# First attention: far rows stored ready for use, constants stored from two queues, margins cleared by VectorE

### Which function is being tuned?

```python
q, k, v = (h @ W + b for each of Wq, Wk, Wv)      # (2, 16, 1024, 8)
pos_k, pos_q = rel_embeddings @ Wk + bk, rel_embeddings @ Wq + bq
scores = q @ k.T / sqrt(3 * 8)
scores += gather(q @ pos_k.T, bucket(i - j)) / sqrt(3 * 8)
scores += gather(k @ pos_q.T, bucket(i - j)).T / sqrt(3 * 8)
ctx = softmax(scores) @ v
x = x + layernorm(ctx @ Wo + bo + h) * ln_scale + ln_bias
```

### Which lines change?

The far rows of kp and km are stored twice in DRAM, below each other, so that one load fetches all 18 of them; those of kx are stored in a buffer of their own (kxf), already cut to the columns in use. Each head has 9 loads of operands in place of 12. The preparation has 24 stores of far rows in place of 8, and 26 of constants in place of 10, of which SyncE's queue issues 13 and ScalarE's 13. In the second stage VectorE clears tb, qb, kb, q and the margins of pwin, GpSimd only v and the corners of cwin; the first head's band operands are loaded as soon as three buffers are clear.

```diff
--- before.py
+++ after.py
@@ -243,17 +243,18 @@
         qh = st.dram("qh", (G, STACK, SEQ), BF16)
         qf = st.dram("qf", (G, FARROWS, SEQ), BF16)
         kh = st.dram("kh", (G, STACK, SEQ), BF16)
-        kf = st.dram("kf", (2, G, FARROWS, SEQ), BF16)
+        kf = st.dram("kf", (2, G, 2 * FARROWS, SEQ), BF16)
+        kxf = st.dram("kxf", (G, 2 * FARROWS, SEQ // 2), BF16)
         tab = st.dram("tab", (G, STACK, 2 * P), BF16)
 
         SKEW = P * (2 * P + 1)
         win = st.dram("win", (2, 2, QT, SKEW))
-        attn_a_prepare(nc, x, d, cst, xn, vh, qh, qf, kh, kf, tab, win, inv_scale)
-        attn_a_heads(nc, cst, ctx, vh, qh, qf, kh, kf, tab, win)
+        attn_a_prepare(nc, x, d, cst, xn, vh, qh, qf, kh, kf, kxf, tab, win, inv_scale)
+        attn_a_heads(nc, cst, ctx, vh, qh, qf, kh, kf, kxf, tab, win)
         attn_a_finish(nc, x, d, cst, xn, ctx)
 
 
-def attn_a_prepare(nc, x, d, cst, xn, vh, qh, qf, kh, kf, tab, win, inv_scale):
+def attn_a_prepare(nc, x, d, cst, xn, vh, qh, qf, kh, kf, kxf, tab, win, inv_scale):
     ident = cst["ident"]
     with stage(nc, "ap") as st:
         xT = st.sb("xT", [D, TOK])
@@ -292,7 +293,20 @@
         t_done = st.sem("t_done")
         split_done, high_done, mid_done = st.sem("split_done"), st.sem("high_done"), st.sem("mid_done")
         fsplit, fhigh, fmid = st.sem("fsplit"), st.sem("fhigh"), st.sem("fmid")
-        stored = st.sem("stored")
+        stored, constants = st.sem("stored"), st.sem("constants")
+
+        def store_constants(eng, b):
+
+            eng.wait_ge(filled, 3)
+            gs = slice(b * HEADS, (b + 1) * HEADS)
+            eng.dma_start(qf[gs, 6:9, :], ones[:]).then_inc(constants, 16)
+            for half in range(2):
+                r = half * FARROWS
+                for sign in range(2):
+                    for rows, src in ((slice(r, r + 3), (ones, zeros)[sign]), (slice(r + 3, r + 6), (zeros, ones)[sign])):
+                        eng.dma_start(kf[sign, gs, rows, :], src[:]).then_inc(constants, 16)
+                        if sign != half:
+                            eng.dma_start(kxf[gs, rows, :], src[:, :, 0:SEQ // 2]).then_inc(constants, 16)
 
         def load(sp):
             for name in ("Wq", "Wk", "Wv"):
@@ -311,14 +325,7 @@
                 for side in range(2):
                     flat = win[slot, side].rearrange("t (p c) -> p t c", p=P)
                     sp.dma_start(flat, zwin[:, 0:QT * 257].rearrange("p (t c) -> p t c", t=QT)).then_inc(stored, 16)
-            for b in range(BATCH):
-                gs = slice(b * HEADS, (b + 1) * HEADS)
-                sp.dma_start(qf[gs, 6:9, :], ones[:]).then_inc(stored, 16)
-                sp.dma_start(kf[0, gs, 0:3, :], ones[:]).then_inc(stored, 16)
-                sp.dma_start(kf[0, gs, 3:6, :], zeros[:]).then_inc(stored, 16)
-                sp.dma_start(kf[1, gs, 0:3, :], zeros[:]).then_inc(stored, 16)
-                sp.dma_start(kf[1, gs, 3:6, :], ones[:]).then_inc(stored, 16)
-
+            store_constants(sp, 1)
         def fill(pool):
             pool.memset(zwin[:], 0.0).then_inc(filled, 1)
             pool.memset(ones[:], 1.0).then_inc(filled, 1)
@@ -335,7 +342,7 @@
             @block.sync
             def _(sp):
                 load(sp)
-                n = 4 + 5 * BATCH
+                n = 4
 
                 sp.wait_ge(t_done, 4)
                 for side, order in ((0, K_PARTS), (1, Q_PARTS)):
@@ -357,8 +364,16 @@
                     gs, ts = slice(b * HEADS, (b + 1) * HEADS), slice(b * SEQ, (b + 1) * SEQ)
                     for sign in range(2):
                         sp.dma_start(qf[gs, 3 * sign:3 * sign + 3, :], far_parts[sign * HEADS:(sign + 1) * HEADS, :, ts]).then_inc(stored, 16)
-                        sp.dma_start(kf[sign, gs, 6:9, :], far_parts[(2 + sign) * HEADS:(3 + sign) * HEADS, :, ts]).then_inc(stored, 16)
-                        n += 2
+                        far_k = far_parts[(2 + sign) * HEADS:(3 + sign) * HEADS, :, ts]
+                        for half in range(2):
+                            rows = slice(half * FARROWS + 6, half * FARROWS + 9)
+                            sp.dma_start(kf[sign, gs, rows, :], far_k).then_inc(stored, 16)
+                        own = slice((1 - sign) * FARROWS + 6, (1 - sign) * FARROWS + 9)
+                        for part in range(3):
+                            sp.dma_start(kxf[gs, own][:, part].rearrange("g (t c) -> g t c", t=QT),
+                                         far_k[:, part].rearrange("g (t h c) -> g t h c", t=QT, h=2)[:, :, 0, :]).then_inc(stored, 16)
+                        n += 6
+                sp.wait_ge(constants, 16 * 13 * BATCH)
                 sp.wait_ge(stored, 16 * n)
 
             @block.tensor
@@ -456,6 +471,7 @@
                 ln.norm.scalar(act)
                 for c in range(NCH):
                     ln.keep(act, c)
+                store_constants(act, 0)
                 act.wait_ge(evac, 8)
                 for i in range(2):
                     act.activation(parts[:, i, 0, :], val[:, i, :], ACT.Copy).then_inc(high_done, 1)
@@ -490,7 +506,7 @@
         eng.wait_ge(sem, value)
 
 
-def attn_a_heads(nc, cst, ctx, vh, qh, qf, kh, kf, tab, win):
+def attn_a_heads(nc, cst, ctx, vh, qh, qf, kh, kf, kxf, tab, win):
     ident = cst["ident"]
     G = BATCH * HEADS
     NSTEP = 2 * QT
@@ -535,7 +551,7 @@
         base_done, window_added = st.sem("base_done"), st.sem("window_added")
         max_ready, probs_ready = st.sem("max_ready"), st.sem("probs_ready")
         probs_turned, kept_a, kept_v = st.sem("probs_turned"), st.sem("kept_a"), st.sem("kept_v")
-        corners = st.sem("corners")
+        corners, margins = st.sem("corners"), st.sem("margins")
         v_clear, v_placed = st.sem("v_clear"), st.sem("v_placed")
         pv_done, out_kept, gathered = st.sem("pv_done"), st.sem("out_kept"), st.sem("gathered")
         rinv_ready, ctx_kept = st.sem("rinv_ready"), st.sem("ctx_kept")
@@ -560,18 +576,16 @@
 
                 def load_head(g, par):
 
+                    far = slice(STACK, KROWS)
                     upper, lower = slice(STACK, STACK + FARROWS), slice(STACK + FARROWS, KROWS)
                     halves = lambda a: a.rearrange("r (t h c) -> r t h c", t=QT, h=2)
                     q_far, q_rows = halves(qf[g]), q_s[:, par, :]
-                    for dst, src in ((q_s[0:STACK, par, :], qh[g]), (kp_s[0:STACK, par, :], kh[g]),
+                    for dst, src in ((q_s[0:STACK, par, :], qh[g]), (kp_s[0:STACK, par, :], kh[g]), (km_s[0:STACK, par, :], kh[g]),
                                      (halves(q_rows[upper])[:, :, 0, :], q_far[:, :, 0, :]),
                                      (halves(q_rows[lower])[:, :, 1, :], q_far[:, :, 1, :]),
-                                     (kp_s[upper, par, :], kf[0, g]), (kp_s[lower, par, :], kf[0, g]),
-                                     (km_s[0:STACK, par, :], kh[g]), (km_s[upper, par, :], kf[1, g]),
-                                     (km_s[lower, par, :], kf[1, g]),
                                      (kx_s[0:STACK, par], halves(kh[g])[:, :, 0, :]),
-                                     (kx_s[upper, par], halves(kf[1, g])[:, :, 0, :]),
-                                     (kx_s[lower, par], halves(kf[0, g])[:, :, 0, :])):
+                                     (kp_s[far, par, :], kf[0, g]), (km_s[far, par, :], kf[1, g]),
+                                     (kx_s[far, par].rearrange("r t c -> r (t c)"), kxf[g])):
                         sp.dma_start(dst, src).then_inc(base_ops[par], 16)
 
                 def window_trip(g, par):
@@ -598,13 +612,14 @@
                         load_head(g1, 1 - par)
                         window_trip(g1, 1 - par)
 
+                sp.wait_ge(ops_clear, 3)
+                load_band(0, 0)
                 sp.dma_start(masks[:, 0, :], cst["mask_c"]).then_inc(mask_loaded, 16)
                 sp.dma_start(masks[:, 1, :], cst["mask_p"]).then_inc(mask_loaded, 16)
                 sp.dma_start(gather[:], cst["gather8"]).then_inc(mask_loaded, 16)
                 sp.wait_ge(ops_clear, 4)
-                load_band(0, 0)
+                load_head(0, 0)
                 load_band(1, 1)
-                load_head(0, 0)
                 window_trip(0, 0)
                 passes(sp, run)
 
@@ -674,7 +689,7 @@
                         n, par, t = NSTEP * i + s, s // QT, s % QT
                         more = not (last and par == 1)
                         if t == 0:
-                            pe.wait_ge(base_ops[par], 192 * (i + 1))
+                            pe.wait_ge(base_ops[par], 144 * (i + 1))
                         if t in (0, PAIRS - 1):
                             pe.wait_ge(win_loaded[par][t // (PAIRS - 1)], 64 * (i + 1))
                         if not (first and s < 2):
@@ -694,13 +709,13 @@
                             pe.wait_ge(band_raw, PAIRS * (2 * i + par + 1) + t)
                             band_tiles(t, 1 - par)
 
```

(20 more changed lines are left out.)

### What did one profiled run look like?

How to read it: one execution, slowest core, us unless ns; L and a number is a source line. 1 busy time by engine, 2 the same in 40 slices (tenths; PEclk the granted TensorE clock), 3 DMA queues, 4 the chain that set the end, 5 groups by cost and what they waited for, 6 DMA issues and landing times. The chain is left out here.

```text
span 3221.7 us, 64736 instructions
## 1 busy us (share of the span) xinstructions
PE 2512.5 (78%) x22782; PEld 1629.4 (51%) x22782; DVE 2095.0 (65%) x3613; ACT 1544.0 (48%) x2590; POOL 900.4 (28%) x1319
## 2 busy tenths in 40 slices
PE   2799999889947967966877777756888888867667
PEld 1577777677724734745635535522333333235445
DVE  4578788778867647648786466556565666644554
ACT  1566666566635435436744344322444444443443
POOL 2433343333326026010052143102222222221121
PEclk7799999999978988978988888876777777778989
DMA  7555555555412002000020011032111111100000
GB/s 192 126 131 135 133 133 131 130 132 138 116 36 49 8 25 50 7 12 1 3 60 23 14 42 27 14 126 75 40 40 40 40 40 40 40 15 5 9 12 21
DMA packets 250811, 194.01 MB, mean 60 GB/s; under 512 B 64308, under 2 KB 216456, under 8 KB 248616
## 3 DMA queue, kind: packets, MB, share of 16 engines
q1 hardware_dynamic: 250664, 192.02, 23.3%
HBM read 112.69 MB, written 60.24 MB: 54 GB/s over the span
## 5 line engine op out<-in xcount | busy, mean ns | idle before, releaser
L2316 ACT ACTIVATE dh_probT<-dh_tt 128x1024 f32<-128x1024 f32 x288 | 291.4, 1028 | 369.4 <-PE dh_tt L2088 369.4
L748 DVE TENSOR_REDUCE ah_negmax<-ah_scores 128x1 f32<-128x1024 f32 x256 | 313.4, 1224 | 8.8
L2249 DVE TENSOR_REDUCE dh_tile_max<-dh_sa 128x8 f32<-128x1024 f32 x192 | 234.6, 1222 | 111.0 <-PE dh_sa L2053 110.6
L772 ACT ACTIVATE ah_probT<-ah_turned 128x512 f32<-128x512 f32 x256 | 152.9, 597 | 299.5 <-PE ah_turned L648 299.4
L648 PE MATMUL ah_turned<-ident_s,ah_prob 128*128 128x128 f32 x2048 | 289.9, 287 | 0.0
L788 ACT ACTIVATE ah_prob<-ah_scores,ah_negmax 128x1024 f32<-128x1024 f32 x256 | 283.7, 1108 | 11.8 <-DVE ah_negmax L748 11.8
L818 POOL TENSOR_TENSOR ah_far<-ah_masks,ah_raw 128x512 f32<-128x512 f32 x128 | 134.1, 1048 | 468.3 <-ACT ah_raw L778 467.7
L648 PEld LDWEIGHTS ah_turned<-ident_s,ah_prob 128*128 128x128 f32 x2048 | 256.1, 158 | 0.3 <-issue 0.3
L2117 PE MATMUL dh_outp<-dh_probT,dh_v 128*32 128x512 f32 (+3 forms) x1536 | 236.8, 661 | 3.3 <-ACT dh_outT L2321 2.5
L745 DVE TENSOR_TENSOR ah_scores<-ah_scores,ah_cwin 128x256 f32<-128x256 f32 (+1 forms) x256 | 106.4, 416 | 161.9 <-PE ah_scores L638 159.3
L733 DVE COPY ah_probT<-ah_turned 128x512 f32<-128x512 f32 x256 | 176.6, 690 | 26.8 <-PE ah_turned L648 26.5
(11 more groups left out here) (500 smaller groups left out, 6146.9 us busy)
## 6 DMA issues: line engine op xcount, KB each, us to landing
aa_win<-ah_band SPq DMA_DIRECT2D x128, 256.0 KB, 4.2
ah_pwin<-aa_win SPq DMA_DIRECT2D x128, 192.0 KB, 3.2
ah_cwin<-aa_win SPq DMA_DIRECT2D x128, 192.0 KB, 3.7
ffn0a_v_prev<-ffn0a_v_own SPq DMA_DIRECT2D x14, 520.0 KB, 4.5
ffn1a_v_prev<-ffn1a_v_own SPq DMA_DIRECT2D x14, 520.0 KB, 4.8
dh_q_s<-df_qh SPq DMA_DIRECT2D x64, 96.0 KB
dh_k_s<-df_kh SPq DMA_DIRECT2D x64, 96.0 KB
dh_q_t<-df_qh SPq DMA_DIRECT2D x64, 96.0 KB, 2.4
```

The costliest lines, as they stand in the source:

```text
L748: dve.tensor_reduce(negmax[:, s % 2:s % 2 + 1], row, AX.X, ALU.max, negate=True).then_inc(max_ready, 1)
L772: act.activation(probT[:, s % 2, 0:QT // 2, :], turned[:, 0:QT // 2, :], ACT.Copy).then_inc(kept_a, 1)
L2249: dve.tensor_reduce(dst, src, AX.X, ALU.max).then_inc(s_max, 1)
L2316: act.activation(probT[:, j], tt[:, (TS * par + j) % 2], ACT.Exp).then_inc(exp_done, 1)
```

### What were the times without the change?

| | |
|---|---|
| time, median of 3 | 3221.74 us (3218.37 to 3222.42) |
| profiled execution: own time | 3223.4 us |
| profiled execution: span of the core | 3221.7 us |
| mean granted TensorE clock | 0.857 |
| busy: TensorE, VectorE, ScalarE, GpSimd | 2512.5, 2095.0, 1544.0, 900.4 us |
| DMA, mean over the span | 60 GB/s |

### What was predicted before the run?

The prediction took SyncE's queue to bound the heads loop: -60 us in the loop and net +10 ahead of it (+17, -7) gave -50, so 3171 us, 8 times in 10 between 3148 and 3200.

### Did it help?

The edit saved 1.6% of the run time.

| | before | after |
|---|---|---|
| time, median of 4 | 3222.08 us (3218.37 to 3226.39) | 3170.57 us (3169.95 to 3170.92) |
| ratio, 95% interval | | 0.9839 (0.9822 to 0.9857) |
| profiled execution: span | 3221.7 us | 3169.2 us |
| mean granted TensorE clock | 0.857 | 0.865 |

What follows compares the result with a forecast made beforehand.

Steps and rivals of the forecast that it cites:

- what sets the pace: Heads loop: SyncE's queue, issuing or awaiting its own window stores, sets 24.46 us a head; saving 2.2 gives -60 us.
- The case that the prediction named for a slower kernel: Heads loop: TensorE's work or the window's round trip holds it, saved issues become waiting, 3232 us; slower given 0.04.
- What the three merged loads give: Loads per head: kp about 0.40 us and km 0.33 saved, kx 1.3; 2.0 us, with spaces 2.2.
- TensorE follows: Heads loop: TensorE waited 54.9 us in 26 heads, 2.1 a head, about the saving, so it can follow.
- What the start costs: Ahead of the loop: +17 us in preparation, first band product about 7 us sooner after its start, net +10 us.
- the constants: Preparation: three more constants on SyncE add 3 us.
- ScalarE issues its 13 stores ahead of its splits: Preparation: ScalarE's own 13 issues delay its splits a little, within the +17 us together.
- the 16 additional stores at the end: End of preparation: 16 more SyncE stores at 0.84 us a scattered one, so 13 us.
- The clears: Second stage: VectorE clearing four buffers and pwin's margins should start the first band product about 7 us sooner.

### Why was the prediction right?

The prediction said 3171 us and the time was 3170.57. Its account of what sets the pace held. That the number fits within half a microsecond is partly luck, as several terms were off and cancel. In the profiled executions the first score came 10.4 us later (10 were predicted), the loop was 61.0 us shorter (60 were predicted), and all that follows the loop was 1.9 us shorter (nothing was predicted).

**What sets the pace of the loop: right.** The main cause of the 51.5 us is time that SyncE's queue no longer spends on issuing loads, 2.1 us a head where 2.2 were predicted. The mean period from head to head (from the third load of qb to the last) fell from 24.94 to 22.95 us. The stretch from TensorE's first score to VectorE's last maximum fell from 791.1 us (97.93 to 889.03) to 730.1 (108.34 to 838.45), so by 61.0 us; 60 were predicted. Beside the loads the queue makes the window's trip for each head: it stores the near terms to DRAM (aa_win) and, when they have landed, loads them back (cwin, pwin). Its waits for these stores stayed as they were. The queue's own waits in the loop (us in total, times, longest), kernel before:

```profile
SPq L589 <- DMA aa_win<-ah_band: 242.6, 63, 5.0
SPq L584 <- POOL ah_band L821: 0.9, 3, 0.5
SPq L575 <- DVE ah_scores L745: 0.2, 1, 0.2
```

and kernel after:

```profile
SPq L603 <- DMA aa_win<-ah_band: 241.2, 63, 4.8
SPq L598 <- POOL ah_band L841: 4.6, 7, 1.3
SPq L589 <- DVE ah_scores L760: 1.2, 5, 0.3
```

In both the queue hardly ever waits for an engine (1.1 and 5.8 us in all); it issues, or it waits for its own stores. So a microsecond of issuing should be a microsecond of the period, and two runs show it from both sides. With the loads per head put back as they were, the kernel took 65 us more than with the change. With the change's loads kept, but one load of 48 rows cut into six issues of the same bytes, it took 64 us more. The strongest rival, that the scattered 128-byte pieces of the old kx loads burdened the transfers, would have left the second run where it was. The case that the prediction named for a slower kernel, a loop held by TensorE or by the window's round trip so that saved issues only become waiting, did not occur.

**What the three merged loads give: right.** The prediction put 1.3 us a head to kx and 0.7 to kp and km. With only kx's two scattered loads put back the kernel took 48 us more, with only those of kp and km put back 26 us more; over 30 heads the predicted 1.3 and 0.7 would be 39 and 21, so both came out somewhat dearer (the old kx pair took 1.82 us in that kernel, where 1.68 were read before). It is the time of the issues that counts: kx is one issue of the three.

**TensorE follows: right, but the reason given is only half of it.** The prediction held that TensorE's wait for the window, 2.1 us a head, was about as large as the saving, so that TensorE could follow. But 54.9 us in 26 waits is 2.1 us a wait; the stretch of 750 us that it was read from holds 30 heads, so it was 1.8 us a head. And of the 54.9 us that TensorE waited for the window within the loop, only 28.5 went: 26.4 are left. The engines' busy time in the loop, kernel before and then kernel after (columns: stretch and its length, then busy us of PE, PEld, DVE, ACT and POOL, granted clock, DMA share, GB/s):

```profile
97.90:888.90 791.00, 730.49 (x8716) 579.47 (x8716) 635.52 (x1077) 490.33 (x886) 293.62 (x279) 0.93 0.54 131
```

```profile
108.30:838.40 730.10, 698.95 (x8716) 556.82 (x8716) 634.80 (x1077) 490.76 (x886) 294.03 (x279) 0.98 0.61 141
```

TensorE's idle time fell by 29.4 us (791.00 - 730.49 to 730.10 - 698.95), and its busy time, for the same 8716 matmul records, by 31.5: half of the room came with the granted clock, which rose from 0.93 to 0.98 as the waits grew shorter. The prediction had no such term. The clock has two levels, 1.2 and 2.4 GHz, so it was at the lower one for a smaller part of the loop. With only kx's two old loads put back it was at 0.93 again, and the same 8716 records took 726.9 us. The Trainium skill, "TensorE: Matmul & The Clock Gate", section "What's actually happening", says the same of the direction: "the default state is throttled, and activity releases the throttle." The traces agree: in the kernel before it was 0.50 in the nearly idle stretch from 67 to 98 us and 0.93 in a loop with long waits, and 0.98 in the kernel after with shorter ones. As TensorE still waits for the window after the change, and the queue hardly for any engine, the queue still sets the pace.

**What the start costs: the sum near, two terms wrong.** The prediction said +17 us in the preparation and -7 in the second stage. The first instruction of the second stage moved from 67.46 to 86.37 us, +18.9, and from there to the first score it took 22.0 us in place of 30.5, -8.5; the first score came 10.4 us later, where +10 was said. But inside the preparation the constants were put at 3 us, three issues more on SyncE, and cost 11.5 (from the first of them to the stores of the table 25.4 us in place of 13.9). Of that 2.2 came back behind them: 1.7 was a wait of the queue for VectorE's splits, which is gone, and the rest shorter issues. That ScalarE issues its 13 stores ahead of its splits was expected to add a little; the queue waits for no split in the kernel after. And the 16 additional stores at the end were put at 13 us and cost 10.0 (17.0 us in place of 7.0). The error was to count issues where the bytes set the pace: the constants grew from 983 to 2163 KB, worked out from the diff (98 KB for three rows of 16 heads, 49 KB for half rows), and 1180 KB in 11.5 us is 103 KB a microsecond, near the 98 KB in 0.92 us that the last of these stores took in the kernel before. That the second queue took 13 of the stores helped nothing that shows: with all 26 on SyncE's queue they ended at 46.2 us in place of 46.0, and the ratio to the kernel before was 0.9837 in place of 0.9839, each known to 0.002. Side by side each queue took 1.76 us for a store of 98 KB, and SyncE's alone 0.88. The Trainium skill, "DMA: Bandwidth & Descriptors", section "Issuing engines are not separate DMA queues", says that DMAs run on the same 16 DMA engines whichever engine starts them, and that several issuing engines save only the issue time; this run agrees.

**The clears: right, a little too small.** The prediction gave 7 us to VectorE clearing four operands and the margins of pwin in GpSimd's place; the stage gained 8.5 up to its first score. VectorE cleared an operand of 66 by 2048 bfloat16 in 0.91 us (the next began 1.08 us after it) where GpSimd took 1.80, and GpSimd was free for the band. With the clears back on GpSimd the first score came 5.9 us later and the kernel took 12 us more, with an interval of roughly 4 to 20; in its profiled execution most of the 5.9 us had gone by the end of the loop, so that what the clears are worth in the whole time stays open. The rest of the 8.5 us was not tried by itself; the new order of the loads, in which the first band operands go ahead of the masks, may be part of it.

### What carries over to other kernels?

When a loop's DMA queue issues and waits only for its own transfers, sum its issue times by the timeline: each microsecond taken out there comes off every pass, however little of the span it is. That should end when no other engine waits for the queue any more; no run here came to that point. Merge the loads that take long to issue first, and lay the rows down in DRAM as the loop wants them; a store paid once (here about 19 us in the preparation) buys a load saved 32 times. But cost such stores by their bytes where the transfers are already busy (a DMA share of 0.91 from 20 to 67 us in the kernel before); a second queue gave nothing there.

### What did the runs show of the hardware?

- The time to issue a load doesn't follow its bytes or pieces. Nine rows in 72 pieces of 128 bytes took 0.84 us (half of a pair of 1.68), but 48 rows in 384 such pieces 0.62, 48 whole rows of 2 KB 0.37, 18 whole rows 0.28 to 0.39, and eight whole rows 0.43 with the space behind them (a sixth of 2.59). The cause stays open.
- With shorter waits for data TensorE's granted clock rose as well: of the 61 us saved in the loop 31.5 are shorter busy time, at a granted clock of 0.98 in place of 0.93.
- The same loop took 730 us in the kernel after and 761 in the kernel with all constants from SyncE, which was timed on another chip or at another time. Of the 31 us, 28 are the queue's waits for its window stores: 269.6 us in place of 241.2. What made these longer stays open.
- With two queues storing at once, each took 1.76 us to issue a store of 98 KB, and one queue alone 0.88: a long issue can be the transfers' pace and not the queue's own cost.
